# Loading x of a block for 32 partitions instead of four times, and copying it with GpSimd

## The diff under test

Ahead of the pieces of a block's last chunk, one load now brings x of the block to partitions 0 to 31. For the first two blocks the loads of x stood behind the last chunk; for the others they already stood ahead of it. GpSimd copies partitions 0 to 31 to 32 to 63, then 0 to 63 to 64 to 127, before it begins the block's degrees. Before the copies it waits for the load and for the scaling of the block before; the wait for the load behind the first power is gone.

```diff
         def x_block(engine, k, done):
             par, g0, n = k % 2, FIRST[k] // SQ, GROUPS[k]
-            for q in range(QUARTERS):
-                engine.dma_start(xs[SQ * q:SQ * q + SQ, par, 0:n, :],
-                                 x_groups[:, g0:g0 + n, :]).then_inc(done, 16)
+            engine.dma_start(xs[0:SQ, par, 0:n, :], x_groups[:, g0:g0 + n, :]).then_inc(done, 16)
...
-                if k >= 2 and n % CHUNKS == CHUNKS - 1:
-                    sp.wait_ge(multiplied, CHUNKS * (k - 1))
+                if n % CHUNKS == CHUNKS - 1:
+                    if k >= 2:
+                        sp.wait_ge(multiplied, CHUNKS * (k - 1))
                     x_block(sp, k, x_loaded[k % 2])
...
-                if k < 2 and n % CHUNKS == CHUNKS - 1:
-                    x_block(sp, k, x_loaded[k])
...
+            def copies(k):
+                par, n = k % 2, GROUPS[k]
+                pool.wait_ge(x_loaded[par], 16 * (k // 2 + 1))
+                if k:
+                    pool.wait_ge(scaled, len(CUTS) * k)
+                nc.gpsimd.tensor_copy(xs[SQ:2 * SQ, par, 0:n, :], xs[0:SQ, par, 0:n, :]).then_inc(copied, 1)
+                pool.wait_ge(copied, 2 * k + 1)
+                nc.gpsimd.tensor_copy(xs[2 * SQ:P, par, 0:n, :], xs[0:2 * SQ, par, 0:n, :]).then_inc(copied, 1)
+                pool.wait_ge(copied, 2 * k + 2)
+
             def degrees_and_scale(k):
                 n = GROUPS[k]
                 degrees(k)
                 power(k, 0, CUTS[1])
-                pool.wait_ge(x_loaded[k % 2], 16 * QUARTERS * (k // 2 + 1))
                 pool.wait_ge(dinv_ready, 2 * k + 1)
...
             for k in range(BLOCKS):
+                copies(k)
                 degrees_and_scale(k)
```

More of the change, by code:

```diff
@@ L154, in gcn_kernel @@
         landed = [[sem(f"landed{i}_{p}") for p in range(PIECES)] for i in range(LANDINGS)]
+        copied = sem("copied")
         x_loaded = [sem(f"x_loaded{i}") for i in range(2)]
```

## The program it belongs to

```python
deg = jnp.sum(adj, axis=0) + 1.0
dinv = deg ** (-0.5)
adj_ = dinv[:, None] * adj * dinv[None, :]
support = input @ weight
out = adj_ @ support + input @ self_weight + bias
out = jax.nn.relu(out) + input
# then layer norm of out over the 128 features, times ln_gamma, plus ln_beta
```

## The kernel as it stood

| | |
|---|---|
| time, median of 3 runs | 1000.79 us (999.38 to 1001.2) |
| time of the profiled execution | 997.51 us, span 995.7 us |
| PE busy | 922.8 us (93%) |
| DVE busy | 827.7 us (83%) |
| ACT busy | 720.6 us (72%) |
| POOL busy | 235.0 us (24%) |
| loads and stores, q1 | 297.83 MB, 90.7% of 16 engines |
| loads of x per block of 352, before | 4 of 176 KB |
| chain that ended last | PE 81%, SPq 8%, DVE 4%, DMA 3% |

### Its profile

One profiled execution on the slowest core, in us unless ns is written; L12 is line 12 of the kernel. 1 busy time (PEld: TensorE's weight loads), 2 busy tenths in 40 slices (PEclk: granted clock), 3 DMA queues, 4 the chain that ended last, 5 costly groups with the idle time before them and its releaser, 6 DMA issues.

```text
span 995.7 us, 21516 instructions
## 1 busy us (share of the span) xinstructions
PE 922.8 (93%) x8448; PEld 450.5 (45%) x8448; DVE 827.7 (83%) x720; ACT 720.6 (72%) x2607; POOL 235.0 (24%) x442
## 2 busy tenths in 40 slices
PE   0777999999999999999999999999999999999971
PEld 0333444444444444444444444444444444445551
DVE  6999988798788798798798798798798797866687
ACT  5565978877777787787787777877878878741564
POOL 0223033022022022022121121120220230230677
PEclk9988999999999999999999999999999999999995
DMA  9999999989999889999899999999999999999112
GB/s 287 336 362 363 355 303 351 322 311 351 316 316 351 302 327 344 311 327 333 308 346 326 315 340 321 315 337 326 315 335 320 315 345 317 315 220 177 34 57 81
DMA packets 280902, 299.53 MB, mean 301 GB/s; under 512 B 41104, under 2 KB 278672, under 8 KB 280800
## 3 DMA queue, kind: packets, MB, share of 16 engines
q1 hardware_dynamic: 280640, 297.83, 90.7%
q0 software_dynamic: 160, 0.33, 0.1%
HBM read 293.93 MB, written 4.19 MB: 299 GB/s over the span
## 4 chain that ended last, share of the span: by engine, by line
PE 81%; SPq 8%; DVE 4%; DMA 3%; issue 1%; ACT 1%; POOL 1%; DVEq 0%; ACTq 0%; POOLq 0%
PE bank L353 80%; SPq L214 7%; DMA store<-in_adj_dram 3%; SPq L200 2%; DVE store L548 1%; ACT store L456 1%; PE bank L370 1%; DVE agg L521 1%; PE bank L379 1%; DVE shift L539 1%; DVE agg L490 0%; DVE partial L496 0%; ACT store L448 0%; DVE mean_var L528 0%; DVE store L597 0%
## 5 line engine op out<-in xcount | busy, mean ns | idle before, releaser
L353 PE MATMUL bank<-store,xs 32*128 32x512 f32 x8192 | 888.9, 591 | 45.2 <-POOL xs L287 42.3
L419 ACT ACTIVATE junk<-store 128x512 bf16<-128x512 f32 (+1 forms) x1255 | 666.1, 532 | 207.4 <-DVE store L479 125.2
L479 DVE STREAM_TRANSPOSE store<-store 128x1408 f32<-128x1408 f32 (+2 forms) x384 | 597.8, 1584 | 132.6 <-DMA store<-in_adj_dram 127.3
L353 PEld LDWEIGHTS bank<-store,xs 32*128 32x128 f32 x8192 | 418.4, 186 | 508.8 <-issue 453.9
L419 ACT ACTIVATION_READ_ACCUMULATOR junk<-store 128x1 f32 x1255 | 234.3, 187 | 0.0
L490 DVE TENSOR_TENSOR agg<-agg,bank 128x2048 f32<-128x2048 f32 x65 | 146.3, 2250 | 0.1
L251 POOL TENSOR_TENSOR first_sum<-partial 128x11 f32<-128x11 f32 (+2 forms) x24 | 5.1, 211 | 459.3 <-ACT junk L419 459.3
L287 POOL TENSOR_TENSOR xs<-xs,dinv 128x256 f32<-128x256 f32 (+3 forms) x72 | 67.3, 948 | 5.3
L281 POOL TENSOR_TENSOR dinv<-degree,minus_half 128x2 f32<-128x2 f32 (+3 forms) x48 | 59.1, 1232 | 1.9
L261 POOL TENSOR_TENSOR row_sum<-partial 128x11 f32<-128x11 f32 (+2 forms) x24 | 5.0, 208 | 226.9 <-ACT junk L419 214.7
L456 ACT ACTIVATE store<-store,shift,rstd 128x128 f32<-128x128 f32 x64 | 26.4, 482 | 26.4 <-DVE shift L539 26.4
(11 more groups left out here) (31 smaller groups left out, 121.1 us busy)
## 6 DMA issues: line engine op xcount, KB each, us to landing
store<-in_adj_dram SPq DMA_DIRECT2D x352, 704.0 KB, 7.8
xs<-in_x_dram SPq DMA_DIRECT2D x88, 176.0 KB, 3.5
store<-in_adj_dram SPq DMA_DIRECT2D x16, 512.0 KB, 8.8
store<-in_adj_dram SPq DMA_DIRECT2D x16, 384.0 KB, 7.1
store<-in_x_dram SPq DMA_DIRECT2D x16, 256.0 KB, 6.0
out_dram<-store SPq DMA_DIRECT2D x16, 256.0 KB, 2.3
xs<-in_x_dram SPq DMA_DIRECT2D x4, 128.0 KB, 6.9
xs<-in_x_dram SPq DMA_DIRECT2D x4, 96.0 KB, 5.5
```

The lines of the kernel that those rows point to most:

```text
L353: mm = nc.tensor.matmul(to[:, q, :], xs[strip, k % 2, g, :], tiles[strip, :, SQ * g:SQ * g + SQ], start=g == 0 and not continues(n), stop= ...
L419: nc.scalar.activation(junk[:, count[0] % 2, 0:size].rearrange("p (t r) -> p t r", r=SQ), chunk_store(n)[:, tiles, SQ * g:SQ * g + SQ], AC ...
L479: nc.vector.transpose(here, here).then_inc(transposed, 1)
```

## On the chip

Change in run time: -0.82%.

The changed kernel takes 992.1 us (991.74 to 993.05, 4 runs) against 1001.0 us (999.38 to 1001.47) beside it: ratio 0.9918, 95% interval 0.9904 to 0.9932, so 8.2 us faster by the ratio (6.8 to 9.6; the two medians lie 8.9 us apart). The profiled execution took 993.05 us with a span of 991.3 us. 3.3 us were forecast.

What follows compares the result with a forecast made beforehand. TensorE was taken as nearly unbroken from 95.54 us, so block 2's start sets the end. Block 2 starting 2.0 + 1.9 - 0.7 = 3.2 us earlier gave 997.5 us, range 995.4 to 1000.0.

Steps and rivals of the forecast that it cites:

- first cause: Start-up: with three of four x loads removed, chunks land sooner and block 2 begins 3.2 us earlier.
- Only the start matters; loads saved behind block 2 buy nothing: From 95.54 us until the last block TensorE runs almost without a break, so loads saved there gain nothing.
- Block 2 starts 3.2 us earlier: Start-up: VectorE gains 2.0 us in block 1 and 1.9 in block 2, less 0.7 us delay of block 0.
- The term of block 2: VectorE in block 2: a 1.39 us wait for loads and about 0.5 us of smaller waits go, 1.9 us.
- The shift is kept to the end: Later blocks: the 3.2 us earlier start lasts to the end, since there too the last chunk lands sooner.
- The copies are off the path: GpSimd in each block: copies of 2.8 us each, 5.5 us per block, run while it idles waiting for sums.
- The strongest way to the other side: Copies or late x hold back scaling about 0.1 us in each of 22 blocks, some 1003 us; slower had chance 0.06.

## Afterwards

### Why the prediction was wrong

The direction and its first cause were right; the size was not: 997.5 us were forecast with a low end of 995.4, and 992.1 us were measured. The main cause of the gain is that three quarters of the x loads no longer stand in the load queue ahead of the adjacency: with the three loads put back beside GpSimd's copies the kernel took 999.14 us, as the kernel before did in the same comparison (999.34 us). That gives an earlier start of block 2 (4.2 us) and fewer waits of TensorE in the later blocks (2.2 us against a trace of before near its median). Putting the loads back brings back both their time in the queue and their bytes, so which of the two weighs more stays open.

Where the time went is seen by cutting the traces at two points, the first product of block 2 and the first self product of the tail, the part with the self term, the output and the layer norm (times in us):

| kernel | time of the profiled execution | block 2 starts | from there to the tail | tail to the end |
|---|---|---|---|---|
| before, first profile | 997.51 | 95.54 | 811.46 | 88.7 |
| before, second profile | 999.42 | 95.50 | 813.31 | 88.7 |
| changed | 993.05 | 91.35 | 811.11 | 88.8 |
| changed, second profile | 993.09 | 91.38 | 811.11 | 88.8 |
| changed in blocks 0 to 2 only | 994.77 | 90.58 | 813.60 | 88.7 |
| changed in blocks 3 to 23 only | 996.94 | 95.76 | 810.67 | 88.8 |
| changed, with the three loads put back | 997.12 | 94.07 | 812.45 | 88.7 |

- "Only the start matters; loads saved behind block 2 buy nothing": this is the step that failed. The prediction searched for TensorE's waits for scaled x and priced the later loads at zero, because in the one trace it had TensorE hardly waited (0.7 us for adds). That execution was faster than the timed ones. A second trace of the same kernel, at 999.42 us close to its median, has 2.2 us of waits after block 2 begins. They are waits for VectorE's adds, not for x: four x loads go out ahead of a block's last chunk, the chunk lands late, VectorE transposes it before it adds an older PSUM bank, and TensorE waits for the bank. With the change in blocks 3 to 23 alone there was no such wait, and the kernel was faster by 0.28% (0.15 to 0.41), 2.8 us; the unchanged kernel in that comparison came out 0.13% (0 to 0.26) below its own baseline, so part of the 2.8 us may be an error of the comparison. Against the ten executions of the unchanged kernel that ran beside it the gain is 1.5 us on average (998.09 against 999.56).
- "Block 2 starts 3.2 us earlier" (2.0 us of waits before block 1, 1.9 us before block 2, less 0.7 us for the load that moves ahead of block 0's last chunk): right in kind, 4.2 us in size. Block 1 began 1.2 us earlier, near the 1.3 us that 2.0 less 0.7 make, but by luck, as neither term came; against the first trace of before it is the earlier start of block 0 (1.1 us). One load held the queue for 1.12 us instead of 0.7, yet no delay of block 0 showed: it began at 29.59 us, between the 30.71 and 29.32 us of two traces of before. The waits before block 1 hardly shrank, as four of about 0.26 us stayed and one of 1.09 us for TensorE's first products was new. The term of block 2 was too small: 3.0 us came between the starts of blocks 1 and 2, where 1.9 were forecast. The 1.9 us of waits did go; most of the rest is that VectorE's transposes now follow each other without a break, at 1.54 us each (12.32 us for eight) where one that had waited for its load took 1.65. From the 1.09 us wait to block 2's reduction VectorE had no idle time left, so the start is now limited by VectorE. With the change in blocks 0 to 2 alone the kernel took 994.94 us, 0.57% less (0.36 to 0.78).
- "The shift is kept to the end": right. The tail takes 88.7 to 88.8 us in each of the seven traces.
- "The copies are off the path": right, and they were cheaper than the estimate, 1.35 us each instead of 2.8. The estimate came from a multiplication of 1152 elements with two inputs, whose row merges pieces of 384 and 768; a copy has one input. In block 2 they ended 7.7 us before GpSimd's next sums were ready, and at least 2.6 us before them in every block of both traces of the changed kernel.
- The strongest way to the other side, scaling held back by copies or by a late x, did not happen: after block 2 TensorE's matmuls had no wait for scaled x.

Against the second trace of before the change gains 4.15 us at the start and 2.2 us behind it, and the spans differ by 6.2 us. The two comparisons of times give 8.2 us (6.8 to 9.6) and 7.5 us (6.2 to 8.9). What lies between is up to some 2 us in executions that have no trace. More or longer waits of the same kind would explain it: the kernel before does spread over 998.97 to 1004.25 us where the changed one stays within 991.74 to 993.46. An offset of the comparison would too: the unchanged kernel run in the place of a changed one came out 0.13%, 1.3 us, below its baseline, and measured against those ten executions the two parts of the change gain 4.5 and 1.5 us on average, 6.0 together, near the 6.2 us between the spans of the traces. Neither was shown.

### What to carry to other kernels

Where one engine is busy throughout, a load saved elsewhere can still pay, if that engine's inputs come only just in time: look at the slack of every producer that it waits for (here the adds as much as the scaled x), and at whether the profiled execution is a typical one. In a start-up that loads feed, count the small operands by the time that they hold the queue, not by their bytes: here one load of x with 176 KB held it for 1.63 us, and the 704 KB adj pieces behind it for 1.75 us each (27.97 us for 16). Then find the engine that becomes the limit next, for it caps the gain: 7.8 us of queue bought 4.2 us here. Copying from one quarter of the partitions to the others on an idle engine replaced loads here at no cost that the time shows, as it ended before that engine's next input.

### What the runs showed of the hardware

- A byte of x cost more DMA time than a byte of adj. The change took 297.83 - 285.24 = 12.59 MB from the queue and 0.907 x 995.7 - 0.856 x 991.3 = 54.5 us of the 16 engines' time, 4.3 us per MB; all loads and stores of before took 903.1 / 297.83 = 3.0 us per MB. The second traces of both kernels give 4.0 and 3.0. Rows of x are 512 bytes, rows of adj in a block of 352 are 1408. The Trainium skill, "DMA: Bandwidth & Descriptors", Specifications, names 512 bytes as the least transfer for line rate; these loads meet it and still took 1.3 to 1.4 times the mean per byte. That the short rows are the reason is not shown, since a load of x also fills 32 partitions where one of adj fills 128.
- In the crowded start one load of x with 176 KB held SyncE's queue for 1.63 us, in the later blocks for 0.33 us.
- GpSimd copied 1408 float32 per partition in 1.35 us, for 32 and for 64 partitions alike (0.96 ns per element), where its multiplication of two inputs took 2.26 us for 1152 elements (1.96 ns). The Trainium skill, "GPSIMD Engine Reference", Engine selection, calls operations with one input roughly line-rate there and those with two about twice as slow as VectorE's; the trace agrees as far as it goes: about twice the time per element with two inputs, the multiplication on 128 partitions and the copies on 32 and 64.
